# LSH attention in a language-model tower: rotations copied to SBUF, sums ahead of the hits' turn, first two fills joined

## The chip, the cores and the metric

One core of a Trainium2 chip runs the whole program. The metric is device time in microseconds (us), lower is better. Engines: PE is TensorE (PEld its weight loads), DVE is VectorE, ACT is ScalarE, POOL is GpSimd, SP issues DMAs.

## The reference

The program is a token embedding with two layers of reversible LSH attention and feed-forward, then a gated recurrence and a mixture of experts. The change touches only the attention of layer 1 (in layer 0 its input is zero):

```python
qk = (x @ Wqk).reshape(b, s, H, DH).transpose(0, 2, 1, 3)
v = (x @ Wv).reshape(b, s, H, DH).transpose(0, 2, 1, 3)
rot = jnp.einsum('bhsd,hrdk->bhrsk', qk, rots)
buckets = jnp.argmax(jnp.concatenate([rot, -rot], -1), -1)
order = jnp.argsort(buckets, axis=-1)      # tokens sorted by bucket, in chunks of 64
k = sqk / (jnp.linalg.norm(sqk, axis=-1, keepdims=True) + 1e-06)
kk = jnp.concatenate([k, jnp.roll(k, 1, axis=3)], axis=4)   # own chunk and the one before
scores = jnp.einsum('bhrcwd,bhrcud->bhrcwu', sqk, kk) / jnp.sqrt(jnp.float32(DH))
attn = jax.nn.softmax(scores, axis=-1)
out = jnp.einsum('bhrcwu,bhrcud->bhrcwd', attn, vv)         # back in token order, mean of 4 hashes
```

There are 32 sequences of 256 tokens, 8 heads of 16, 4 hashes of 64 buckets, width 128, all in float32.

## The kernel before

`attention()` runs over 8 groups of 4 sequences. Step b of a group handles one sequence: while it attends to sequence n, it prepares the windows of sequence n + 1 and hashes one sequence of the next group. Instead of sorting, the kernel makes the exponentials of all 256x256 scores of a head (`exps`, two halves t of the keys), a 0/1 matrix of chunk membership (`cn_`, turned and copied to `ctm`, `ctb`), and window masks `mt`. A **fill** (L959) is the product of `ctm` with the weighted masks `wm` into two of the PSUM banks 0 to 3; a **weighing** (L764) multiplies a fill into the exponentials `ee`. Each step has four of both, i = 0 to 3.

PSUM is shared tightly. Banks 4 to 7 hold in turn scores t0, scores t1 and the rotations (`rotate`, L884), banks 0 and 1 the fills, the hits turned (`turn_hits`) and the keys (`index`), bank 2 the window sums, denominators and `back`, bank 3 attend's and output's results.

Each engine has a hand-written instruction order; semaphores tie them. The queues in an ordinary step (b < 3), with more groups to come:

- TensorE (L988): fills 0 and 1, scores t1 of n+1, fills 2 and 3, turn_c, rotate, windows, turn_hits, sums (L935), index, attend (L972), denominators (L945), output (L981), scores t0 of n+2, back (L952).
- VectorE (L788): four weighings, `extremes` (max and min reduction of the rotations in PSUM, L676 and L677, and the winners' small instructions L678 to L684), `window_sum` (L769), `mark` (compares the rotations with the winning value, L692), `invert` (L773), `residual` (L782, L785), `spread` (L777).
- ScalarE (L1166): exp t1, take_c, take_windows, take_hits, take_keys, take_o, spread_r, exp t0 of n+2.

In step b = 2 turn_hits of the group's last sequence stands ahead of back. Step b = 3 has index of that sequence, take_keys, then on VectorE the `search` for the chunks' limits (with the residual at its point 8, the squares of the group after next at 4, guards at 1), on ScalarE `front_in`, both exps, and `take_qv`, `root` and `take_qk` of the group after next. `start_group` (L1043) then turns the chunks, prepares the first sequence, and rotates the first sequence of the group after next.

## Time and profile before

| | |
|---|---|
| time, median of 3 runs | 1693.04 us (1679.85 to 1694.76) |
| profiled execution | 1691.38 us |
| its span, first to last instruction | 1689.4 us |
| mean granted TensorE clock | 0.818 of 2.4 GHz |
| PE, DVE, ACT, POOL busy | 1206.4, 1063.7, 704.1, 416.7 us |
| layer 0, before attention | 0 to 154 us |
| attention | 154 to 1060 us |
| feed-forward, recurrence, experts | 1060 to 1689 us |

A line of the profile gives an instruction's line in the kernel, its engine, output and inputs, and the idle time of the engine just before it with what ended it. A granted clock of 1.00 is 2.4 GHz and of 0.50 is 1.2 GHz; a value between is a mix of the two over a stretch. The span is what the views show; the execution's time holds 2 us more.

### The profile page before, as it was taken

The page shows a single profiled execution, that of the slowest core. Times are in us where ns is not written, and L with a number is a line of the kernel's source. Part 1 is how long each engine was busy: PE and PEld are TensorE (multiplying, and loading weights), DVE is VectorE, ACT ScalarE, POOL GpSimd, SP SyncE. Part 2 cuts the span into 40 slices and gives each one's busy share as a digit, 9 for nine tenths or more (in the row PEclk, how much of TensorE's full clock was granted, in tenths as well). Part 3 has the DMA queues.
Part 4 walks back from the last instruction along what each step waited for, and adds up shares of the span by engine and source line. Part 5 has one row for each costly group of instructions (what it writes and reads, how often), then busy time and mean ns, then how long its engine had stood idle before and what let it go on. Part 6 is the DMA issues. An engine that isn't in the chain of part 4 may idle for free. (4 is left out here: it accounts for less than half of the span.)

```text
span 1689.4 us, 26966 instructions
## 1 busy us (share of the span) xinstructions
PE 1206.4 (71%) x10371; PEld 890.1 (53%) x10371; DVE 1063.7 (63%) x2234; ACT 704.1 (42%) x1107; POOL 416.7 (25%) x412
## 2 busy tenths in 40 slices
PE   4996568859588585785867847799795233876765
PEld 2775445546455464564645624467574113765654
DVE  3664677677767687676867754453498667555521
ACT  3663433534535355353443422444694611222221
POOL 6700000000000000000000000760243502788887
PEclk9997757868868698796887877799797555899897
DMA  7800000000000000000000000000012201333333
GB/s 80 54 4 7 0 1 2 1 1 1 1 2 2 0 2 1 2 2 1 2 1 1 2 1 1 13 0 0 10 51 67 78 6 55 52 57 66 54 56 35
DMA packets 52345, 32.59 MB, mean 19 GB/s; under 512 B 15616, under 2 KB 48384, under 8 KB 52224
## 3 DMA queue, kind: packets, MB, share of 16 engines
q0 software_dynamic: 16128, 15.02, 8.2%
q1 hardware_dynamic: 36096, 15.89, 3.5%
q8 instruction: 84, 1.38, 0.3%
q14 instruction: 37, 0.30, 0.1%
HBM read 17.00 MB, written 13.89 MB: 18 GB/s over the span
## 5 line engine op out<-in xcount | busy, mean ns | idle before, releaser
L1235 POOL CAST at_cp<-at_cn 128x128 f32<-128x128 bf16 x64 | 16.8, 297 | 907.0 <-DVE at_cn L757 708.0
L764 DVE TENSOR_TENSOR at_ee<-ps,at_ee 128x1024 f32<-128x1024 f32 x128 | 150.8, 1219 | 65.9 <-PE ps L967 64.0
L1988 ACT ACTIVATE ex_ht<-ps,ex_bs 128x256 f32<-128x256 f32 x160 | 66.8, 470 | 207.3 <-PE ps L1939 201.5
L1129 ACT ACTIVATE at_ee<-ps 128x2048 f32<-128x2048 f32 x64 | 120.1, 1877 | 75.7 <-PE ps L920 75.4
L1817 POOL DMA_INDIRECT out_dram<-ex_yw,gather_i x80 | 127.8, 1598 | 40.5 <-issue 21.9
L967 PE MATMUL ps<-at_wm,at_ctm 32*128 32x256 f32 x1024 | 109.3, 436 | 29.5 <-DVE at_wm L777 18.6
L920 PE MATMUL ps<-at_qf,at_kf 32*128 32x256 f32 x1024 | 87.6, 461 | 37.4 <-ACT at_ee L1129 22.9
L1802 POOL DMA_INDIRECT ex_xg<-expert_rows,gather_i x80 | 82.1, 1026 | 99.5 <-DVE gather_i L1852 75.4
L967 PEld LDWEIGHTS ps<-at_wm,at_ctm 32*128 32x128 f32 x1024 | 72.1, 205 | 57.1 <-DVE at_ee L764 26.7
L941 PE MATMUL ps<-at_ee,at_cp 128*32 128x256 f32 x1024 | 96.9, 544 | 5.2 <-ACT at_mt L1153 5.2
L676 DVE TENSOR_REDUCE at_hi<-ps 128x64 f32<-128x2048 f32 x32 | 73.3, 2291 | 38.4 <-PE ps L884 38.4
L1939 PE MATMUL ps<-ex_xt,ex_we 128*128 128x256 f32 x320 | 89.5, 429 | 0.0
L1952 PE MATMUL ps<-ex_we,ex_ht 128*128 128x128 f32 x640 | 86.6, 294 | 0.0
L920 PEld LDWEIGHTS ps<-at_qf,at_kf 32*128 32x128 f32 x1024 | 59.5, 221 | 47.8 <-ACT at_ee L1129 25.9
L1134 ACT ACTIVATE at_hits_t<-ps 128x2048 bf16<-128x2048 bf16 x32 | 60.1, 1877 | 58.3 <-PE ps L896 58.3
L1952 PEld LDWEIGHTS ps<-ex_we,ex_ht 128*128 128x128 f32 x640 | 83.6, 211 | 0.1
L1857 DVE COPY ex_xt<-ps 128x256 f32<-128x256 f32 x40 | 17.0, 424 | 104.7 <-PE ps L1927 104.7
L692 DVE TENSOR_TENSOR at_lt<-ps,at_lo 128x2048 bf16<-128x2048 f32 x32 | 73.0, 2281 | 3.2 <-PE ps L858 3.1
L977 PE MATMUL ps<-at_ee,at_vp 128*32 128x256 f32 x1024 | 73.1, 414 | 1.5 <-DVE at_ee L764 1.5
L677 DVE TENSOR_REDUCE at_lo<-ps 128x64 f32<-128x2048 f32 x32 | 72.9, 2279 | 0.0
L1843 DVE TENSOR_TENSOR ex_one_hot<-ps,list_lo 128x2048 bf16<-128x2048 f32 x32 | 72.7, 2283 | 0.3
L330 ACT ACTIVATE f_ht<-ps,b1c 128x512 f32<-128x512 f32 x64 | 44.0, 687 | 62.7 <-PE ps L284 62.7
(300 smaller groups left out, 2728.9 us busy)
## 6 DMA issues: line engine op xcount, KB each, us to landing
out_dram<-x SPq DMA_DIRECT2D x16, 256.0 KB, 2.3
expert_rows<-ro_xh SPq DMA_DIRECT2D x16, 256.0 KB, 2.4
ex_we<-in_ew_dram SPq DMA_DIRECT2D x16, 256.0 KB, 3.4
ex_xg<-expert_rows,gather_i POOLq DMA_INDIRECT x80, 2.5
out_dram<-ex_yw,gather_i POOLq DMA_INDIRECT x80, 3.3
x<-in_emb_dram,f_ids POOLq DMA_INDIRECT x64, 5.1
f_w<-in_W_dram SPq DMA_DIRECT2D x4, 256.0 KB, 3.4
const<-in_consts_dram SPq DMA_DIRECT2D x1, 567.5 KB
```

The source lines that it names most:

```text
L676: nc.vector.tensor_reduce(hi[:], rot, AX.X, ALU.max)
L692: nc.vector.tensor_tensor(hits, rot, lo_[:].unsqueeze(2).broadcast_to((P, 2 * XR, NK)), ALU.is_equal).then_inc(s_hit, 1)
L764: nc.vector.tensor_tensor(e2, ps[:, j:j + 2, :].rearrange("p b w -> p (b w)"), e2, ALU.mult)\
L920: ins = nc.tensor.matmul(ps[:, 4 + j, e * S:(e + 1) * S], kf[32 * j:32 * j + 32, v, e, b * S + t * P:b * S + (t + 1) * P], qf[32 * j:32 * ...
L941: ins = nc.tensor.matmul(d_ps[32 * j:32 * j + 32, :], cp[:, b % 2, t, h, :], ee[:, b % 2, t, h, :], start=(i == 0), stop=(i == 3))
L967: ins = nc.tensor.matmul(ps[:, j, e * S:(e + 1) * S], ctm[32 * j:32 * j + 32, e, t * P:(t + 1) * P], wm[32 * j:32 * j + 32, :], start=True ...
L977: ins = nc.tensor.matmul(o_ps[32 * j:32 * j + 32, :], vp_[:, u, 2 * b + t, h, :], ee[:, b % 2, t, h, :], start=(i == 0), stop=(i == 3))
L1129: nc.scalar.activation(ee[:, b % 2, t, :, :].rearrange("p h w -> p (h w)"), ps[:, 4:8, :].rearrange("p b w -> p (b w)"), ACT.Exp).then_inc ...
L1802: nc.gpsimd.indirect_dma_start(out=xg[:, n % NBUF, t, :], out_offset=None, in_=rows_dram, in_offset=bass.IndirectOffsetOnAxis(ap=gather_i[ ...
L1817: nc.gpsimd.indirect_dma_start(out=out_rows, in_=yw[:, m % NBUF, t, :], in_offset=None, out_offset=bass.IndirectOffsetOnAxis(ap=gather_i[: ...
L1939: ins = nc.tensor.matmul(ps[:, 2 + pair % 3, c % 2 * S:(c % 2 + 1) * S], we1[:, e % 2, c * P:(c + 1) * P], xt[:, n % 2, :], start=True, st ...
L1952: ins = nc.tensor.matmul(ps[:, 6 + n % 2, t * P:(t + 1) * P], ht[:, n % 2, c, t * P:(t + 1) * P], we2[:, e % 2, c, :], start=(c == 0), sto ...
```

## The change

- ScalarE copies each rotation of the groups after the first from PSUM to SBUF (`copy_rot`, into `k_tm`'s memory under the name `turned`). `extremes` and `mark` read the copy, and scores wait for the copy rather than for the mark. Since the copy overwrites `k_tm`, guards sets its column of 0.25 anew.
- The winners' small instructions leave `extremes` and stand behind window_sum; mark stands behind invert. For the first group the old form remains as `first_hash`.
- TensorE: fills 0 and 1 become `fill_first`, with the loops turned so that one pass goes over four row strips, and one signal for both. rotate goes ahead of turn_c, sums ahead of windows and turn_hits, denominators ahead of attend, index behind attend, back ahead of scores t0. The last hits' turn moves from step b = 2 into b = 3, and its index behind fills 2 and 3. In start_group the rotation goes first and scores ahead of denominators.
- ScalarE: the queue follows: copy_rot behind exp t1, spread_r ahead of take_o and take_keys, exp t0 ahead of spread_r in start_group.
- The residual stands ahead of the spread in VectorE's queue, as it did before.

```diff
-                        def extremes(g, p):
-                            m = g * GB + p
-                            link = Chain(dve, c_hash, m * K_HASH)
-                            dve.wait_ge(s_rot, m + 1)
...
+                        def extremes(g, p):
                             m = g * GB + p
+                            link = Chain(dve, c_hash, (g - 1) * (GB * K_HASH) + (p * K_HASH + 3 * GB))
+                            dve.wait_ge(s_copy, (g - 1) * GB + p + 1)
+                            nc.vector.tensor_reduce(hi[:], rsb, AX.X, ALU.max)
+                            link(nc.vector.tensor_reduce(lo_[:], rsb, AX.X, ALU.min))
+
+                        def winners(g, p):
+                            link = Chain(dve, c_hash, (g - 1) * (GB * K_HASH) + (p * K_HASH + 3 * GB + 1))
+                            link(nc.vector.scalar_tensor_tensor(out=pos_wins[:], in0=lo_[:], scalar=-1.0, in1=hi[:],
+                                                                op0=ALU.mult, op1=ALU.is_le))
+                            signs(p)
+                            nc.vector.copy_predicated(lo_[:], pos_wins[:], hi[:]).then_inc(s_lo, 1)
+
+                        def mark(g, p):
+                            dve.wait_ge(s_lo, (g - 1) * GB + p + 1)
+                            dve.wait_ge(s_ht, g * GB + p)
+                            nc.vector.tensor_tensor(hits, rsb, lo_[:].unsqueeze(2).broadcast_to((P, 2 * XR, NK)),
                                                     ALU.is_equal).then_inc(s_hit, 1)
...
                         def window_sum(n):
                             dve.wait_ge(s_d, n + 1)
+                            dve.wait_ge(s_mts, n + 1)
                             nc.vector.tensor_tensor(ws[:], d_ps, mt[:], ALU.mult).then_inc(s_xw, 1)
...
                                 window_sum(n + 1)
                                 if more:
+                                    winners(g + 1, b + 1)
+                                invert(n + 1)
+                                if more:
                                     mark(g + 1, b + 1)
-                                invert(n + 1)
                                 residual(n)
                                 spread(n + 1)
...
+                        def fill_first(n):
+                            pe.wait_ge(s_wm, n + 1)
+                            for e in range(2):
+                                for j in range(HP):
+                                    ins = nc.tensor.matmul(ps[:, j, e * S:(e + 1) * S], ctm[32 * j:32 * j + 32, e, 0:P],
+                                                           wm[32 * j:32 * j + 32, :], start=True, stop=True)
+                            ins.then_inc(s_g, 2)
...
-                            fill(n, 0)
-                            fill(n, 1)
+                            fill_first(n)
                             if b < 3:
                                 pe.wait_ge(s_exp, (n + 1) * 2 + 1)
                                 scores(n + 1, u, b + 1, 1)
                             elif more:
-                                index(g + 1, 3, 6)
-                                pe.wait_ge(s_keys, (g + 1) * GB + GB)
-                                scores(n + 1, v, 0, 0)
+                                turn_hits(g + 1, 3, 4)
                             fill(n, 2)
                             fill(n, 3)
                             if b < 3:
-                                pe.wait_ge(s_a, n * 4 + 3)
-                                turn_c(n + 1, u, b + 1)
                                 if more:
                                     pe.wait_ge(s_exp, (n + 1) * 2 + 2)
                                     rotate(g + 1, v, b + 1)
-                                windows(n + 1)
-                                pe.wait_ge(s_mts, n + 2)
-                                if more:
-                                    turn_hits(g + 1, b, 0)
+                                pe.wait_ge(s_a, n * 4 + 3)
+                                turn_c(n + 1, u, b + 1)
                                 pe.wait_ge(s_a, n * 4 + 4)
                                 sums(n + 1, b + 1)
+                                windows(n + 1)
+                                if more:
+                                    pe.wait_ge(s_mts, n + 2)
+                                    turn_hits(g + 1, b, 0)
+                                denominators(n + 1)
+                                attend(n, u, b)
                                 if more:
                                     index(g + 1, b, 0)
-                                attend(n, u, b)
-                                denominators(n + 1)
                                 output(n)
+                                back(n + 1)
                                 if b < 2:
                                     pe.wait_ge(s_exp, (n + 1) * 2 + 2)
                                     if more:
-                                        pe.wait_ge(s_hit, (g + 1) * GB + b + 2)
+                                        pe.wait_ge(s_copy, g * GB + b + 2)
                                     scores(n + 2, u, b + 2, 0)
-                                elif more:
-                                    turn_hits(g + 1, 3, 4)
-                                back(n + 1)
                             else:
                                 if more:
+                                    index(g + 1, 3, 6)
+                                    pe.wait_ge(s_keys, (g + 1) * GB + GB)
+                                    scores(n + 1, v, 0, 0)
...
                         def start_group(g, v, n, ahead, u):
+                            if ahead is not None:
+                                pe.wait_ge(s_qkf, ahead * 2 + 2)
+                                rotate(ahead, u, 0)
                             turn_chunks(g)
                             pe.wait_ge(s_c, g + 1)
                             turn_c(n, v, 0)
-                            if ahead is not None:
-                                pe.wait_ge(s_qkf, ahead * 2 + 2)
-                                rotate(ahead, u, 0)
+                            sums(n, 0)
                             windows(n)
-                            pe.wait_ge(s_mts, n + 1)
-                            sums(n, 0)
-                            denominators(n)
                             pe.wait_ge(s_exp, n * 2 + 2)
...
+                        def copy_rot(g, p):
+                            m = g * GB + p
+                            act.wait_ge(s_rot, m + 1)
+                            act.wait_ge(s_hit, m)
+                            nc.scalar.activation(turned[:].rearrange("p x w -> p (x w)"),
+                                                 ps[:, 4:8, :].rearrange("p b w -> p (b w)"), ACT.Identity).then_inc(s_copy, 1)
...
                                 exps(n + 1, b + 1, 1)
+                                if more:
+                                    copy_rot(g + 1, b + 1)
                                 take_c(n + 1)
                                 take_windows(n + 1)
                                 if more:
                                     take_hits(g + 1, b, 0)
+                                spread_r(n + 1)
+                                take_o(n)
+                                if more:
                                     take_keys(g + 1, b, 0)
-                                take_o(n)
-                                spread_r(n + 1)
```

## Rows read from the trace of the kernel before

**Rows 1.** Stretches: length; PE, PEld, DVE, ACT, POOL busy; clock; ordinary steps, then boundaries.

```profile
261.00:318.00 57.00, 51.44 (x603) 36.89 (x603) 43.05 (x49) 24.94 (x31) 0.53 (x2) 0.82 0.01 2
...
sum 387.40, PE 346.60 PEld 251.30 DVE 300.01 ACT 175.21 POOL 3.72; mean PE 49.51 PEld 35.90 DVE 42.86 ACT 25.03 POOL 0.53
...
sum 311.40, PE 183.29 PEld 128.41 DVE 210.69 ACT 140.88 POOL 9.43; mean PE 30.55 PEld 21.40 DVE 35.11 ACT 23.48 POOL 1.57
```

**Rows 2.** Stretches: two single ordinary steps, from spread to spread.

```profile
478.30:499.80 21.50, 19.19 (x201) 14.17 (x201) 14.35 (x16) 8.03 (x11) 0.53 (x2) 0.67 0.01 3
499.80:516.50 16.70, 14.72 (x201) 10.52 (x201) 14.10 (x16) 8.51 (x11) 0.00 (x0) 1.00 0.00 1
```

**Rows 3.** Timeline of a step at full clock: start, length, engine, line, operation.

```profile
499.19 1.88 ACT L1129 ACTIVATE at_ee<-ps 128x2048 f32<-128x2048 f32 x1 [0.77 <-PE ps L920]
...
500.37 1.16 PE L967 MATMUL ps<-at_wm,at_ctm 32*128 32x256 f32 x16 [0.60 <-DVE at_wm L777]
...
501.54 4.82 DVE L764 TENSOR_TENSOR at_ee<-ps,at_ee 128x1024 f32<-128x1024 f32 x4 [1.32 <-PE ps L967]
502.44 1.88 ACT L1129 ACTIVATE at_ee<-ps 128x2048 f32<-128x2048 f32 x1 [1.37 <-PE ps L920]
...
505.50 1.17 PE L884 MATMUL ps<-at_rots,at_qf 16*128 16x128 f32 x32
...
506.74 2.29 DVE L676 TENSOR_REDUCE at_hi<-ps 128x64 f32<-128x2048 f32 x1 [0.38 <-PE ps L884]
...
510.64 0.77 PEld L904 LDWEIGHTS ps<-at_hits_t,at_wkey 128*32 128x32 bf16 x8 [0.58 <-ACT at_hits_t L1134]
...
511.53 1.51 PEld L977 LDWEIGHTS ps<-at_ee,at_vp 128*32 128x32 f32 x30
...
512.34 2.28 DVE L692 TENSOR_TENSOR at_lt<-ps,at_lo 128x2048 bf16<-128x2048 f32 x1
...
513.46 0.63 PE L948 MATMUL ps<-const,at_ws 128*128 128x32 f32 x4
...
514.03 0.52 PEld L984 LDWEIGHTS ps<-at_wo,at_ot 128*128 128x128 f32 x4
...
515.00 0.36 DVE L782 TENSOR_TENSOR x<-ps,x 128x256 f32 x1
```

**Rows 4.** Groups by form in attention, then the instructions of line 656.

```profile
L1123 ACT ACTIVATE at_qf<-ps 128x2048 f32<-128x2048 f32 x6 | 11.3, 1877 | 41.6 <-PE ps L867 41.6
...
L656 DVE TENSOR_REDUCE at_nrm<-at_xh x6: 1219/1220/1220, 339.0 to 871.5; 128x64 f32<-128x1024 f32 x6
```

**Rows 5.** Stretches of line 967 alone: fills 0 and 1, then fill 2.

```profile
517.00:518.30 1.30, 1.17 (x16) 0.79 (x16) 1.00 0.00 0
519.50:520.64 1.14, 1.12 (x8) 0.69 (x8) 1.00 0.00 0
```

**Rows 6.** Timeline of a boundary, from its spread to the next.

```profile
535.46 0.42 DVE L777 TENSOR_TENSOR at_wm<-ps,at_mt 128x256 f32<-128x256 f32 x1 [0.16 <-PE ps L955]
...
538.23 0.59 ACT L1140 ACTIVATE at_keys<-ps 32x512 f32<-32x512 f32 x1 [1.39 <-PE ps L907]
538.84 3.19 ACT L1093 ACTIVATE at_xh<-x,at_nmr,rstd 128x128 f32 x8
...
555.47 1.22 DVE L656 TENSOR_REDUCE at_nrm<-at_xh 128x64 f32<-128x1024 f32 x1 [4.33 <-ACT at_xh L1106]
...
569.67 1.88 ACT L1125 ACTIVATE at_kf<-ps 128x2048 f32<-128x2048 f32 x1 [2.96 <-PE ps L867]
...
572.15 0.29 DVE L748 TENSOR_TENSOR at_chunk<-at_chunk,at_flags 128x256 bf16<-128x256 bf16 x1
...
576.61 2.29 DVE L676 TENSOR_REDUCE at_hi<-ps 128x64 f32<-128x2048 f32 x1 [2.54 <-PE ps L884]
...
587.75 0.42 DVE L777 TENSOR_TENSOR at_wm<-ps,at_mt 128x256 f32<-128x256 f32 x1 [2.71 <-PE ps L955]
```

**Rows 7.** Waits of VectorE in attention: in all, times, longest.

```profile
DVE at_ws L769 <- PE ps L941: 30.4, 15, 6.2
```

More of the change, by code:

```diff
@@ L570, in attention @@
                 k_tm = psb("k_tm", [P, TG * H, 32])
+                turned = k_tm
                 qf = psb("qf", [P, 2, 2, GT])
@@ L607, in attention @@
                                       "qk_turned", "qk_ready"))
+                s_copy, s_lo = psem("rotations_copied"), psem("winners")
                 s_rot, s_hit, s_ht, s_hts, s_key, s_keys, s_chunk, s_chT, s_c, s_cp = (
@@ L652, in _ @@
                         rot = ps[:, 4:8, :].rearrange("p j (y k) -> p (j y) k", k=NK)
+                        rsb = turned[:].rearrange("p x w -> p (x w)").rearrange("p (y k) -> p y k", k=NK)
                         def squares(g):
@@ L666, in guards @@
                             link(nc.vector.reciprocal(nrm[:, 0, :], nrm[:, 0, :]))
+                            nc.vector.memset(k_tm[:, :, DH:DH + 1], 0.25)
                             nc.vector.scalar_tensor_tensor(
@@ L811, in step @@
                                 if front:
+                                    winners(g + 2, 0)
+                                invert(n + 1)
+                                if front:
                                     mark(g + 2, 0)
-                                invert(n + 1)
                                 spread(n + 1)
@@ L823, in _ @@
                         dve.wait_ge(s_zero, 6)
-                        nc.vector.memset(k_tm[:, :, DH:DH + 1], 0.25)
                         nc.vector.tensor_copy(wkey[:].rearrange("p h x -> p (h x)"), C("key_weight")).then_inc(s_zero, 1)
@@ L830, in _ @@
                         for p in range(GB):
-                            extremes(0, p)
-                            mark(0, p, first=(p == 0))
+                            first_hash(p)
                             if p == 1:
@@ L840, in _ @@
                         window_sum(0)
+                        winners(1, 0)
+                        invert(0)
                         mark(1, 0)
-                        invert(0)
                         spread(0)
@@ L991, in step @@
                                 pe.wait_ge(s_keys, g * GB + GB)
-                            elif b < 3 and more:
+                            elif more:
                                 pe.wait_ge(s_keys, (g + 1) * GB + b)
-                            fill(n, 0)
-                            fill(n, 1)
+                            fill_first(n)
                             if b < 3:
@@ L1046, in start_group @@
                             turn_c(n, v, 0)
[L1047 to L1049 removed]
+                            sums(n, 0)
                             windows(n)
[L1051 to L1053 removed]
                             pe.wait_ge(s_exp, n * 2 + 2)
                             if ahead is not None:
[L1056 removed]
+                                pe.wait_ge(s_copy, (ahead - 1) * GB + 1)
                             scores(n + 1, v, 1, 0)
+                            denominators(n)
                             back(n)
@@ L1196, in step @@
                                     take_windows(n + 1)
+                                    exps(n + 2, 1, 0)
                                     spread_r(n + 1)
-                                    exps(n + 2, 1, 0)
                         act.wait_ge(s_zero, 2)
@@ L1215, in _ @@
                         take_qk(1, 1)
+                        copy_rot(1, 0)
                         take_c(0, first=True)
                         take_windows(0)
+                        exps(1, 1, 0)
                         spread_r(0)
-                        exps(1, 1, 0)
                         run(act, step)
```

35 lines of the change are left out of this document (18 added, 17 removed).

## The prediction

> **What bounds the kernel now.** I read the page first; its busy shares are averages over stages with different limits and name no bound, so I cut the span into stages. The diff touches only the attention stage, 154 to 1060 us. There the spread (L777) marks a step's start. An ordinary step (b = 0, 1, 2) runs from one spread to the next, 21 of them beside hash work of the next group; the boundary after b = 3 holds the search; the last group has three steps without hash work. The stretches by group [rows 1] give 387.4 us for the 21 ordinary steps (18.45 each; the first group has 57.0 us for three at a granted clock of 0.82) and 311.4 us for the six boundaries with a front. Two single steps [rows 2] show that the length follows the clock: 16.70 us at 1.00 (2.4 GHz throughout), 21.50 us at 0.67, with the same VectorE work, 14.10 and 14.35 us. At full clock VectorE has 2.6 us idle in 16.7: it is the bound, through its order written by hand. At a lower clock TensorE's work between its instructions comes on top.
>
> The timeline of the step at full clock [rows 3] gives the chain. In us after the spread's start: first two fills 0.57 to 1.73; four weighings 1.74 to 6.56; scores t1, exp until 4.52; rotate 5.70 to 6.87; max reduction 6.94; min reduction behind it; mark 12.54 to 14.82; output 14.24; residual 15.20 to 16.26; next spread 16.70.
>
> **The copy.** The reductions now read an SBUF copy of the rotations, made by ScalarE. The nearest row has the same form, PSUM to SBUF, 128x2048, Identity: 1.877 us [rows 4]. It is needed before the max reduction, so only an earlier rotation can hide it. The rotation moves ahead of the one-hot turns and their wait for the third weighing, and then needs only the second exp (4.52) and the fourth fill (issued by about 4.9). So rotate 4.95 to 6.1, copy 6.15 to 8.05, reduction at 8.05 at best instead of 6.94: +1.1, with the weighings over at 6.56 and VectorE idle 1.5. ScalarE gets 28 copies, 53 us, which as load is nothing (25 us busy of 57 in a group [rows 1]); as latency it is on the path. Do the SBUF reads pay? A reduction of 128x1024 from SBUF takes 1.220 us, and four products of 128x1024 from PSUM take 4.82 us, 1.2 each [rows 3, 4], so I take 0 for the two reductions and the mark. The Trainium skill (VectorE: DVE Perf Modes, The TRN2 errata) tabulates a fixed cost of 58 cycles from SBUF against 120 from PSUM; by it 84 instructions would save an estimated 5 us, and the rows here show no such difference. Bounds from rows: 0 to 0.07 us each (1.220 against half of 2.29).
>
> **The order behind the reductions.** Until now, after the min reduction: winners (three small instructions, 0.65), window sum 0.42, mark 2.28, invert 0.55, residual with statistics 1.06, spread; that is 5.3 us from its end (11.4) to 16.70. TensorE had attend out of the way behind the mark. Now denominators stand ahead of attend, and they wait for the window sum, which waits behind both reductions. Queued behind the denominators are attend, index, output, back and scores, and for output waits the residual, for that (in VectorE's order) the spread. From the window sum's start: sum and handover 0.48, denominators 0.57, attend 1.5 to 1.7 (loads 1.51), index 0.95, output to residual 0.97, residual to spread 1.1: 5.6 us. The mark (2.28) is hidden in this. Tail: 5.6 against 5.3, +0.3.
>
> **Scores moved behind back.** Scores t0 of the next step now start some 1.2 us after output (two blocks of the size of denominators to output, 0.57 each) instead of directly behind it, and output itself is nearer to the spread (2.0 us ahead against 2.5). Its exp ends output + 4.3, so 2.35 us into the next step, where it ended 1.27 in before. Scores t1 then run 2.4 to 3.55, exp until 5.5, rotate 5.55 to 6.75, copy until 8.65; and fill 2, queued behind scores t1, starts 3.25 rather than 3.02, the weighings end 6.85. So the reduction starts at 8.7 in steps b = 1 and 2. Step b = 0 escapes, as its exp is done in the boundary.
>
> Sum at full clock: b = 0: 8.05 + 4.55 (both reductions) + 5.6 = 18.2. b = 1, 2: 8.7 + 4.55 + 5.6 = 18.85. Mean 18.6 against 16.7.
>
> **Clock.** Before, the mean step is 18.45 - 16.7 = 1.75 above a step at full clock. Denominators, attend, index and output are now on the path, and at 1.2 GHz they cost more (TensorE's busy time of a step grows from 14.7 to 19.2 us between the steps of [rows 2]), so I take 2.3 above. New mean step 20.9, +2.45; times 21: **+51.5 us**. Bounds: no surcharge at all (+0.15 a step, +3 us); twice 2.3 (23.2, the surcharge of the step at 0.67: +100 us).
>
> **Fills joined.** Fills 0 and 1, two row strips each, take 1.17 us for 16 instructions, while one such fill alone (8) takes 1.12 [rows 5]: they run side by side now. The first weighing starts at the end of both. Joining: 0.
>
> **Boundary.** The last hits' turn and index leave step b = 2 (inside the sum above) and come behind the joined fill and fills 2 and 3. Keys end at 3.37 us after the spread now [rows 6]; then: turn 1.3 to 2.4, hits copied until 4.3, index behind fill 3 until 6.1, keys 6.75. The search may start at 6.8, 0.9 earlier, but that buys nothing: VectorE waits later for squares (start 555.47, 20.0 after the spread), whose chain is ScalarE's: keys, front_in 3.19, two exps, projections. All that is late by 6.75 - 3.37 = +3.35. The tail from the end of the search (572.44) to the spread (587.75) is 15.3 us. The rotation now goes ahead of turn_chunks, so it can start when kf is copied (571.55, 0.9 before the search ends); rotate 2.1 and copy 1.9 end 3.2 after the search, and the max reduction starts at 3.25 instead of 4.17: -0.9. The mark, 2.28, no longer stands ahead of the reciprocal: -2.3. Exp now stands ahead of spread_r, half covered: +0.9. Together -2.3, tail 13.0. Net +1.05, six times: +6.3. The boundary without a front: +1.0. The opening, without the ScalarE chain: -2.3. Last group: sums run earlier, but output behind denominators and scores behind back cost 0.9 in three steps: +2.7. The memset of k_tm's column in guards is some 0.1 us, 8 times, hidden where VectorE waits for the rows of squares; uncovered it is 0.8.
>
> Sum: 51.5 + 6.3 + 1.0 - 2.3 + 2.7 = +59. The profiled execution took 1691.4 us (span 1689.4 and 2 around it), close to the median 1693.0 of the three runs. 1691.4 + 59 = **1750 us**.
>
> **Rivals.** (1) The clock pays it back. If TensorE stays at full clock through the steps, they are 18.6 us against 18.45, the boundaries' +7.3 and the last group's 2.7 remain less 2.3: about 1702 us, no difference to speak of. For it: sums directly behind the fills close the gap in which TensorE waits for windows copied to SBUF. Against it: a new gap of 2 us between turned hits and denominators. 0.14. (2) Faster: the copy is hidden and the hash work no longer holds PSUM, with VectorE's wait for the sums (30.4 us in 15 places [rows 7]) as the place. If the max reduction still started with the weighings' end, steps would lose nothing; then b = 2 gives back 0.9 seven times, the tails of boundary and opening 2.3 eight times, and a third of those 30 us goes: -35, 1656 us. It decides if copies end by 6.6 us after the spread; the second exp ends at 4.52, and rotate plus copy are 3.05 us by rows, so at full clock they can't, and only in steps at 1.2 GHz, where weighings end later too, is it near. 0.08. (3) TensorE falls to 1.2 GHz for most of each step because of the new gap: 23.2 us a step, 1800 us or more. 0.10. (4) Joining over four strips pays. Had the first two fills run one after the other, the join would save up to 1.1 us in 32 steps, 35 us: 1715. The rows of 1.17 and 1.12 us speak against it. 0.03. The Trainium skill (TensorE: Matmul & The Clock Gate, Part 3) has 3.07 times the rate for four row strips over one; here four strips were busy already.
>
> **Numbers.** My forecast, +59 with the copy and the denominators on the path, has 0.65. Its own range is 1715 to 1795. The range for 8 in 10 takes in rival 1 and the lower part of rival 3: 1700 to 1800. This kernel's measurement can tell about 1% from no change. Slower by over 1%: 0.65 + 0.10 + 0.03 = 0.78; within 1%, rival 1: 0.14; faster, rival 2: 0.08.
>
> **What would show it.** The max reduction starts 8.0 to 8.8 us after the spread in steps at full clock, released by ScalarE's copy, with VectorE idle 1.5 to 2 us before it. VectorE idles before the residual, released by output. 21 ordinary steps take about 440 us. Take_keys of b = 3 ends near 6.8 and squares start about 23.4 after the spread. The first weighing still starts 1.74 after the spread. Fills, sums and attend keep their durations at equal clock. I am wrong if the reduction still starts near 7.0, if the steps are under 18 us, or if the clock in the steps differs from 0.86 by more than 0.1.

## The result, and the profile after

The changed kernel takes 1767.82 us (median of 4 runs, 1766.83 to 1771.35) against 1693.9 us for the one before (median of 4, 1679.85 to 1697.37). The ratio is 1.0456, with a 95% interval of 1.0396 to 1.0517: it is slower by 74 us. The forecast was 1750 us, in a range of 1700 to 1800.

The stretches of the attention stage, from the start of one spread to the next, in us. These are the groups of [rows 1], with what lies around them:

| stretch | before | after | forecast of the difference | measured |
|---|---|---|---|---|
| up to the first spread | 261.0 | 260.7 | -2.3 | -0.3 |
| 21 ordinary steps | 387.4 | 444.3 | +51.5 | +56.9 |
| 6 boundaries with a front | 311.4 | 328.7 | +6.3 | +17.3 |
| boundary without a front | 37.2 | 41.9 | +1.0 | +4.7 |
| last three steps | 48.8 | 50.8 | +2.7 | +2.0 |
| behind the last spread | 643.6 | 642.9 | 0 | -0.7 |

The stretches of the kernel after, as [rows 2] has them of before (length; PE, PEld, DVE, ACT, POOL busy; granted clock): a step b = 1, a step b = 2, and three stretches of 2 us inside the latter.

```profile
637.44:658.00 20.56, 16.03 (x209) 10.80 (x201) 14.08 (x18) 10.28 (x11) 0.00 (x0) 0.92 0.00 1
658.00:678.60 20.60, 15.29 (x193) 10.04 (x185) 14.07 (x18) 10.28 (x11) 0.00 (x0) 0.92 0.01 2
...
670.00:672.00 2.00, 0.38 (x4) 0.39 (x4) 1.93 (x5) 1.46 (x1) 0.00 (x0) 1.00 0.00 0
672.00:674.00 2.00, 2.00 (x27) 1.14 (x30) 1.79 (x3) 0.42 (x1) 0.00 (x0) 0.67 0.03 8
674.00:676.00 2.00, 2.00 (x20) 1.05 (x13) 0.99 (x1) 0.38 (x1) 0.00 (x0) 0.50 0.00 0
```

VectorE's own work is what it was, 14.1 us against 14.10 and 14.35 [rows 2]. It idles 6.5 us of a step. All the b = 1 and b = 2 steps but the last group's are now 20.5 to 20.6 us long, where they took 16.5 to 19.4. The b = 0 steps, right behind a boundary, take 20.6 to 24.5, where they took 17.7 to 21.5. The timeline of the step from 658.00, which answers to [rows 3] (start, length, engine, line, operation, idle time before it and what ended it):

```profile
661.54 1.88 ACT L1165 ACTIVATE at_ee<-ps 128x2048 f32<-128x2048 f32 x1 [1.27 <-PE ps L947]
...
663.48 1.17 PE L911 MATMUL ps<-at_rots,at_qf 16*128 16x128 f32 x32 [0.18 <-ACT at_ee L1165]
...
664.72 1.88 ACT L1160 ACTIVATE at_k_tm<-ps 128x2048 f32<-128x2048 f32 x1 [1.29 <-PE ps L911]
...
666.62 2.29 DVE L702 TENSOR_REDUCE at_hi<-at_k_tm 128x64 f32<-128x2048 f32 x1 [1.89 <-ACT at_k_tm L1160]
...
668.48 1.06 PE L923 MATMUL ps<-at_identb,at_lt 128*128 128x128 bf16 x16 [0.55 <-ACT at_mt L1189]
668.83 2.28 DVE L703 TENSOR_REDUCE at_lo<-at_k_tm 128x64 f32<-128x2048 f32 x1
...
671.14 0.42 DVE L793 TENSOR_TENSOR at_ws<-ps,at_mt 128x256 f32<-128x256 f32 x1
...
671.62 0.63 PE L975 MATMUL ps<-const,at_ws 128*128 128x32 f32 x4 [2.07 <-DVE at_ws L793]
...
672.18 3.21 PE L1009 MATMUL ps<-at_ee,at_vp 128*32 128x256 f32 x32
...
675.17 1.49 PE L931 MATMUL ps<-at_hits_t,at_wkey 128*32 128x256 bf16 x8
...
676.70 0.71 PE L1016 MATMUL ps<-at_wo,at_ot 128*128 128x128 f32 x4
...
677.57 0.42 DVE L806 TENSOR_TENSOR x<-ps,x 128x256 f32 x1 [2.58 <-PE ps L1016]
```

Read it as a chain. The rotation waits for the second exp, the copy for the rotation, and the max reduction for the copy: it starts 8.62 us after the spread, where it started 6.94 after it. The hits are turned by 669.54, and TensorE then has nothing it may do until the window sum is there: the denominators stand next in its queue, and they wait 2.07 us. Right behind this pause the granted clock falls from 1.00 to 0.50, and attend, now behind the denominators, runs into it: 3.21 us. It is so in all 21 ordinary steps: the pause is 2.05 to 2.14 us long, and attend behind it takes 2.75 to 3.64 us, where it takes 1.93 at full clock in the kernels below. Index, output and the residual queue behind it, and VectorE waits 2.58 us for output.

The groups by form in the attention stage (count, busy us and mean ns, idle time before them); L676, L677 and L692 were their lines before, with 2291, 2279 and 2281 ns:

```profile
L702 DVE TENSOR_REDUCE at_hi<-at_k_tm 128x64 f32<-128x2048 f32 x28 | 64.0, 2286 | 40.0 <-ACT at_k_tm L1160 39.8
L703 DVE TENSOR_REDUCE at_lo<-at_k_tm 128x64 f32<-128x2048 f32 x28 | 63.7, 2275 | 0.0
L715 DVE TENSOR_TENSOR at_lt<-at_k_tm,at_lo 128x2048 bf16<-128x2048 f32 x28 | 62.4, 2228 | 0.0
...
L1160 ACT ACTIVATE at_k_tm<-ps 128x2048 f32<-128x2048 f32 x28 | 52.6, 1877 | 41.1 <-PE ps L911 41.1
...
L806 DVE TENSOR_TENSOR x<-ps,x 128x256 f32 x24 | 10.2, 424 | 95.9 <-PE ps L1016 95.9
```

VectorE now waits 39.8 us for the copies: 1.9 in each of the 14 steps b = 1 and 2, 1.1 to 1.8 in the steps b = 0, 0.5 or less in the boundaries. It waits 95.9 us for output ahead of the 24 residuals of this form, where the same group had 15.7 before.

In a boundary (timeline, spread at 678.60; in [rows 6] the keys end 3.36 us and the squares start 20.0 us after the spread):

```profile
681.33 1.88 ACT L1170 ACTIVATE at_hits_t<-ps 128x2048 bf16<-128x2048 bf16 x1 [3.94 <-PE ps L923]
...
685.02 0.59 ACT L1176 ACTIVATE at_keys<-ps 32x512 f32<-32x512 f32 x1 [1.81 <-PE ps L934]
685.63 3.19 ACT L1122 ACTIVATE at_xh<-x,at_nmr,rstd 128x128 f32 x8
...
692.79 3.64 PE L1009 MATMUL ps<-at_ee,at_vp 128*32 128x256 f32 x32
...
703.34 1.22 DVE L659 TENSOR_REDUCE at_nrm<-at_xh 128x64 f32<-128x1024 f32 x1 [3.98 <-ACT at_xh L1135]
...
732.14 0.42 DVE L801 TENSOR_TENSOR at_wm<-ps,at_mt 128x256 f32<-128x256 f32 x1 [0.66 <-PE ps L982]
```

The keys end 7.0 us after the spread, 3.65 later than before. What stands behind them in ScalarE's queue is late with them, and the squares start 24.7 after the spread.

### The profile page after: what moved, and what is told of

It reads as the page before. It is cut to its first block and busy times, and to the rows that moved or that the text cites. A ratio compares the mean times of both kernels' runs of the same rounds, so it can differ in the third digit from the quotient of the medians.

```text
span 1769.3 us, 27038 instructions
## 1 busy us (share of the span) xinstructions
PE 1222.8 (69%) x10371; PEld 883.7 (50%) x10371; DVE 1058.2 (60%) x2241; ACT 753.5 (43%) x1135; POOL 414.4 (23%) x412
## 5 line engine op out<-in xcount | busy, mean ns | idle before, releaser
L1275 POOL CAST at_cp<-at_cn 128x128 f32<-128x128 bf16 x64 | 16.5, 293 | 987.1 <-DVE at_cn L780 838.2
L1009 PE MATMUL ps<-at_ee,at_vp 128*32 128x256 f32 x1024 | 101.1, 562 | 1.3 <-DVE at_ee L787 1.3
L702 DVE TENSOR_REDUCE at_hi<-at_k_tm 128x64 f32<-128x2048 f32 x28 | 64.0, 2286 | 40.0 <-ACT at_k_tm L1160 39.8
L806 DVE TENSOR_TENSOR x<-ps,x 128x256 f32 (+1 forms) x32 | 13.6, 424 | 121.7 <-PE ps L1016 121.7
L968 PE MATMUL ps<-at_ee,at_cp 128*32 128x256 f32 x1024 | 77.7, 455 | 9.0 <-DVE at_ee L787 4.8
L999 PE MATMUL ps<-at_wm,at_ctm 32*128 32x256 f32 x512 | 68.8, 418 | 3.8 <-DVE at_ee L787 3.7
L1160 ACT ACTIVATE at_k_tm<-ps 128x2048 f32<-128x2048 f32 x28 | 52.6, 1877 | 41.1 <-PE ps L911 41.1
L1979 PEld LDWEIGHTS ps<-ex_xt,ex_we 128*128 128x128 f32 x320 | 64.7, 213 | 8.7
```

Source lines behind the costliest of these rows:

```text
L968: ins = nc.tensor.matmul(d_ps[32 * j:32 * j + 32, :], cp[:, b % 2, t, h, :], ee[:, b % 2, t, h, :], start=(i == 0), stop=(i == 3))
L999: ins = nc.tensor.matmul(ps[:, j, e * S:(e + 1) * S], ctm[32 * j:32 * j + 32, e, P:2 * P], wm[32 * j:32 * j + 32, :], start=True, stop=True)
L1009: ins = nc.tensor.matmul(o_ps[32 * j:32 * j + 32, :], vp_[:, u, 2 * b + t, h, :], ee[:, b % 2, t, h, :], start=(i == 0), stop=(i == 3))
L1979: ins = nc.tensor.matmul(ps[:, 2 + pair % 3, c % 2 * S:(c % 2 + 1) * S], we1[:, e % 2, c * P:(c + 1) * P], xt[:, n % 2, :], start=True, st ...
```

## The experiments

The kernel with a filled pause and the last two of the list add matmuls whose results nobody reads; no kernel leaves anything out. The ratio of each is to runs of the kernel before on the same chip, the stretches are from its own trace (us):

| kernel | time | ratio to before | 21 steps | 6 boundaries |
|---|---|---|---|---|
| before | 1693.9 | 1 | 387.4 | 311.4 |
| after | 1767.8 | 1.0456 | 444.3 | 328.7 |
| copy alone | 1751.3 | 1.0359 | 439.7 | 318.7 |
| after, no copy | 1691.8 | 1.0003 | 380.2 | 315.5 |
| after, attend first | 1698.7 | 1.0044 | 383.6 | 322.2 |
| after, pause filled | 1733.2 | 1.0252 | 411.1 | 325.3 |
| join alone | 1689.8 | 1.0002 | 390.4 | 312.0 |
| after, hits back | 1741.3 | 1.0281 | 448.2 | 306.8 |
| start's order alone | 1676.0 | 0.9932 | 389.1 | 288.8 |
| after, mended | 1674.7 | 0.9933 | 388.3 | 295.5 |
| proposal | 1648.7 | 0.9754 | 383.9 | 276.1 |
| proposal, search earlier | 1647.1 | 0.9740 | 381.2 | 274.1 |
| proposal, turns filled | 1664.9 | 0.9853 | 385.2 | 289.4 |
| proposal, tail filled | 1638.6 | 0.9697 | 377.0 | 273.1 |

### The copy alone, and the change without it

Only the copy goes into the kernel before. ScalarE takes it behind take_c, and all queues keep their order:

```diff
+                                src = rsb
+                                dve.wait_ge(s_copy, (g - 1) * GB + p + 1)
...
+                            nc.vector.tensor_reduce(hi[:], src, AX.X, ALU.max)
...
-                                        pe.wait_ge(s_hit, (g + 1) * GB + b + 2)
+                                        pe.wait_ge(s_copy, g * GB + b + 2)
...
                                 take_c(n + 1)
+                                if more:
+                                    copy_rot(g + 1, b + 1)
                                 take_windows(n + 1)
```

> The kernel before, with the rotations copied to SBUF by ScalarE, the reductions and the mark reading the copy, and scores waiting for the copy; every queue keeps the order of before, the copy stands behind take_c. My theory (the copy's latency is on VectorE's path in every ordinary step): the max reduction starts 8.5 to 9 us after the spread instead of 6.94, steps of about 20.3 us instead of 18.45, boundaries 1.5 to 2 us longer, together 1690 + 21 x 1.9 + 11 = about 1740 us. Rival (the copy is covered, the loss comes from the order of TensorE's queue): 1690 to 1700 us.

It measured 1751.3 us, 1.0359 [1.0325, 1.0394]: this one edit brings four fifths of the loss, 11 us more than expected. The 21 steps take 52.3 us more. The path is the expected one, with VectorE idle 2.32 us ahead of the max reduction, which starts 8.88 us after the spread in the step from 630.92. But the copy does something else too. take_windows stands behind it in ScalarE's queue, so TensorE waits ahead of the hits' turn:

```profile
639.80 2.29 DVE L684 TENSOR_REDUCE at_hi<-at_k_tm 128x64 f32<-128x2048 f32 x1 [2.32 <-ACT at_k_tm L1138]
...
640.17 1.89 PE L903 MATMUL ps<-at_identb,at_lt 128*128 128x128 bf16 x16 [1.83 <-ACT at_mt L1167]
...
641.98 3.64 PE L948 MATMUL ps<-at_ee,at_cp 128*32 128x256 f32 x32
...
645.77 0.42 DVE L777 TENSOR_TENSOR at_ws<-ps,at_mt 128x256 f32<-128x256 f32 x1 [0.84 <-PE ps L948]
```

```profile
640.00:642.00 2.00, 1.83 (x19) 1.64 (x19) 2.00 (x1) 0.04 (x1) 0.00 (x0) 0.50 0.03 8
```

The clock falls to 0.50 in this pause of 1.83 us. The sums take 3.64 us behind it, where they take 1.93 at full clock, and the window sum waits 0.84 us for them. In all 21 steps the pause is 1.83 to 1.98 us and the sums take 3.25 to 3.64. So a copy opens a pause on TensorE in this order of the queues as well, at another place and with attend ahead of the denominators. How the 52 us divide between the late reduction and the clock was not tested here.

The other way round, in the kernel after with the copy taken out:

```diff
-                            dve.wait_ge(s_copy, (g - 1) * GB + p + 1)
-                            nc.vector.tensor_reduce(hi[:], rsb, AX.X, ALU.max)
+                            dve.wait_ge(s_rot, m + 1)
+                            nc.vector.tensor_reduce(hi[:], rot, AX.X, ALU.max)
...
-                            if ahead is not None:
-                                pe.wait_ge(s_copy, (ahead - 1) * GB + 1)
-                            scores(n + 1, v, 1, 0)
                             denominators(n)
                             back(n)
+                            if ahead is not None:
+                                pe.wait_ge(s_hit, ahead * GB + 1)
+                            scores(n + 1, v, 1, 0)
```

> The changed kernel without the copy: reductions and mark read PSUM again, scores wait for the mark, and in start_group denominators and back go ahead of scores and spread_r ahead of the exponential; all else of the new order stays. My theory: the max reduction starts 6.9 us after the spread, the gap of TensorE ahead of the denominators shrinks from 2.1 to 0.4 us, and with it attend is at full clock; 20.55 - 1.75 = 18.8 us a step or less, 1768 - 37 - 8 = about 1720 us. If the clock stays as in the changed kernel: 1725 to 1735. Rival (the order alone makes the loss): above 1750 us.

In start_group spread_r goes ahead of exp again, too. 1691.8 us, 1.0003 [0.9981, 1.0024], less than the 1720 that I had expected: without the copy the new order of a step costs nothing. Its steps b = 1 and 2 take 17.0 to 17.2 us. TensorE still pauses ahead of the denominators, for 1.2 to 1.4 us and not for 0.4 as expected, but in none of the 21 steps does attend take more than 1.93 us behind it. One such step with its pause, and the forms in that kernel, whose reductions and mark read PSUM:

```profile
615.73:632.75 17.02, 13.54 (x193) 9.37 (x185) 14.09 (x17) 8.52 (x10) 0.00 (x0) 1.00 0.01 2
```

```profile
627.44 0.63 PE L975 MATMUL ps<-const,at_ws 128*128 128x32 f32 x4 [1.23 <-DVE at_ws L793]
```

```profile
L702 DVE TENSOR_REDUCE at_hi<-ps 128x64 f32<-128x2048 f32 x28 | 64.1, 2289 | 0.0
L703 DVE TENSOR_REDUCE at_lo<-ps 128x64 f32<-128x2048 f32 x28 | 63.9, 2281 | 0.0
L715 DVE TENSOR_TENSOR at_lt<-ps,at_lo 128x2048 bf16<-128x2048 f32 x28 | 62.4, 2228 | 0.0
```

With the same order around them, the copy's readers gain 3, 6 and 0 ns an instruction. The mark's 53 ns against before are no effect of SBUF: from PSUM it has the same 2228 here.

### The pause on TensorE: attend put into it, and idle work put into it

```diff
-                                denominators(n + 1)
                                 attend(n, u, b)
+                                denominators(n + 1)
```

> The changed kernel with attend ahead of the denominators in the ordinary steps and in those of the last group; nothing else differs. My theory: attend then fills TensorE's gap of 2.1 us ahead of the denominators, output follows the index some 2.5 us earlier, and only VectorE's own work (winners, reciprocal, mark, residual) is left behind the window sum: 18.2 to 18.6 us a step, 1768 - 21 x 2.1 = about 1722 us. Rival (VectorE's mark is the bound there, not TensorE's queue): 1755 to 1768 us.

One line moved in the kernel after brings back 69 us: 1698.7 us, 1.0044 [1.0019, 1.007]. That is 23 us more than expected; the expectation counted the pause alone and not the clock. The copy is still there, and VectorE still waits 1.65 us for it in the step b = 2 shown here. But this step has a full clock:

```profile
621.11:638.63 17.52, 13.70 (x185) 9.20 (x185) 13.98 (x17) 10.17 (x11) 0.00 (x0) 1.00 0.01 2
```

Attend both left the path and kept the clock. To tell these apart, the same pause was filled with 28 products of the rotation once more, which nobody reads, with attend staying behind the denominators:

```diff
                                     turn_hits(g + 1, b, 0)
+                                    pe.wait_ge(s_copy, g * GB + b + 2)
+                                    again(g + 1, v, b + 1)
                                 denominators(n + 1)
```

> The changed kernel with seven eighths of a rotation's matmuls (28 of 32 in fp32 halves times two) run once more in TensorE's gap ahead of the denominators, into the banks whose copy is done; their results are overwritten unread. It adds work and takes none away. My theory (attend and index run at 1.2 GHz because TensorE pauses 2.1 us before them): granted clock 1.00 in the ordinary steps instead of 0.92, attend 1.9 instead of 3.2 us and index 1.05 instead of 1.5, 20.55 - 1.6 = 18.9 us a step, 1768 - 30 = about 1738 us. Rival (the clock falls whatever stands in the gap, or the gap's matmuls delay the denominators): 1768 us or more.

1733.2 us, 1.0252 [1.0205, 1.03]: 35 us faster than after, for 28 products more in a step (each is two instructions in the trace). Stretch and timeline of a step b = 2:

```profile
641.00:659.92 18.92, 15.38 (x249) 11.02 (x241) 14.08 (x17) 10.29 (x11) 0.00 (x0) 1.00 0.01 2
```

```profile
652.48 1.84 PE L920 MATMUL ps<-at_rots,at_qf 16*128 16x128 f32 x56
...
654.62 0.63 PE L983 MATMUL ps<-const,at_ws 128*128 128x32 f32 x4 [0.30 <-DVE at_ws L793]
...
655.18 1.93 PE L1017 MATMUL ps<-at_ee,at_vp 128*32 128x256 f32 x32
656.94 1.04 PE L939 MATMUL ps<-at_hits_t,at_wkey 128*32 128x256 bf16 x8
```

The idle time ahead of the denominators is 0.30 us instead of 2.07. Attend takes 1.93 us instead of 3.21, index 1.04 instead of 1.49. So a step b = 2 falls in three parts: 20.6 with the pause, 18.9 with its clock kept (1.7 for the clock), 17.5 with attend off the path (1.4, less than attend's 1.93: 0.4 of it is the reduction, which starts 8.22 us after the spread instead of 8.63, and ahead of the residual VectorE now idles no more), 17.0 without the copy (0.5). The steps b = 0 are another matter: with the pause filled they still take 18.45 to 22.4 us, 20.5 on the mean against 22.3 in the kernel after, and only the first of them has a clock of 1.00.

The Trainium skill (TensorE: Matmul & The Clock Gate, A second HAM failure mode) tells of a kernel whose TensorE idles briefly between groups of matmuls, so often that the clock swings between its two levels. The rows agree, with attend as the gauge: 2.75 to 3.64 us behind a pause of 2.05 to 2.14 us, 1.93 behind one of 1.2 to 1.4 (without the copy) or of 0.30 (filled).

### The joined fills

```diff
-                            fill(n, 0)
-                            fill(n, 1)
+                            fill_first(n)
```

> The kernel before with one edit: the first two fills of a step are issued as one group of matmuls over four row strips, the residual staying where it was. Theory (the two fills already ran two strips at a time, and they stand under the exp of the next tile): no change, 1686 to 1696 us, within 0.3%; the four-strip fill takes about as long as the two did. Rival (the join pays): the fill gets about half as long, the step 0.5 us shorter in 27 places, 1677 us. Rival (the join costs, by holding two buffers of PSUM at once): over 1700 us.

1689.8 us against 1690.1, 1.0002 [0.9981, 1.0023]. The joined fill takes 1.15 us in the kernel after, the two took 1.16 and 1.17 [rows 3, 5]. No gain shows, within 0.2%.

### The late hits' turn

```diff
-                                turn_hits(g + 1, 3, 4)
+                                index(g + 1, 3, 6)
+                                pe.wait_ge(s_keys, (g + 1) * GB + GB)
+                                scores(n + 1, v, 0, 0)
...
                                 output(n)
+                                if b == 2 and more:
+                                    turn_hits(g + 1, 3, 4)
                                 back(n + 1)
```

> The kernel after with one edit undone: the last hits' turn and the index load of a group go back to their old places in the third step, ahead of the closing part, so that nothing of them stands in the boundary. Theory (the late hits' turn holds the boundary's keys back): keys 3.4 us after the last weighing again where the kernel after has 7.0, squares at 20 to 21 us where it has 24.5, each boundary 3 to 4 us shorter, the third steps 0 to 1 us longer, in all 1742 to 1752 us against 1768. Rival (the boundary waits for the residual load or the search, whatever the keys do): boundaries within 1 us of 54.8, total 1763 to 1772 us.

The index and the next group's first scores go back ahead of fills 2 and 3 with it, so the run prices the three together. 1741.3 us, 1.0281 [1.0244, 1.0318], 27 us less than after. Keys end at 3.43, squares start at 18.5 to 21.2, six boundaries take 21.9 us less and the one without a front 5.3 less (36.6), while the 21 steps take 3.9 more.

### The order of start_group alone

```diff
+                            if ahead is not None:
+                                pe.wait_ge(s_qkf, ahead * 2 + 2)
+                                rotate(ahead, u, 0)
                             turn_chunks(g)
...
+                            sums(n, 0)
                             windows(n)
-                            pe.wait_ge(s_mts, n + 1)
-                            sums(n, 0)
                             denominators(n)
+                            back(n)
```

> The kernel before with the new order of a step and without the copy: the rotation issued first, the sums ahead of the windows' work, denominators and closing part ahead of the next scores, the inverse ahead of the mark. Theory (the order itself shortens the tail of a step where no copy opens a gap on TensorE): the tail behind the last search falls from 15.3 to 11 to 12 us, boundaries 48 us against 51.9, ordinary steps 17.5 to 18.5 against 18.45, total 1660 to 1672 us. Rival (the order costs the clock also without the copy, since TensorE stands idle until the reductions are done): ordinary steps over 20 us, total over 1720 us.

On VectorE the inverse goes ahead of the mark there. 1676.0 us, 0.9932 [0.9897, 0.9966]. The expectation speaks of the new order of a step; the edit has only that of start_group, and the ordinary steps were left as before (389.1 us), so its rival on them is tested by the kernel without the copy and not here. Tails, from the end of the search to the spread, fall from 15.3 to 12.45, the six boundaries by 22.6 us. Some 17 of these are the tails; the rest lies ahead of them, where the squares start 18.4 us after the spread in five boundaries of six and in three of six before. The median lies above what I expected, 1660 to 1672; its runs reach from 1666.6 to 1684.0, and the profiled one has a span of 1666.7. This is the part of the change that pays, by 0.7%. Which of its moves does it was not tried.

### Both moves undone, and a proposal

The kernel after, copy included, with attend ahead of denominators and the hits' turn back in its place:

> The kernel after, copy and all, with two of its moves undone: attend stands ahead of denominators, and the last hits' turn and its index stand where they did before. Theory (what the change loses is TensorE's pause behind the turned hits and the late keys in the boundary; the two are independent): the gains measured singly add up, 69 us for attend and 27 for the hits' turn, 1767.8 - 69 - 27 = 1672 us; steps 17.5, boundaries 50 to 51.5. Rival (the turn takes up again the gap in which the copy now lies): steps b = 2 over 18.5, total 1685 to 1695 us.

1674.7 us, 0.9933 [0.9907, 0.996]. The two gains add up: 1672 were expected. The steps b = 2 take 18.2 to 18.4, 0.7 to 0.9 more than with attend first alone. The proposal leaves the copy out too. It has the steps of the kernel after without the copy, the hits' turn behind back in step b = 2, and front_in in two halves that ScalarE takes in steps b = 1 and 2:

```diff
+                                if front and b:
+                                    front_in(g + 2, (b - 1,))
```

> A proposal: the kernel after without the copy, with denominators and closing part ahead of the next scores, the last hits' turn in the third step, and the first load of the boundary split in halves into the second and third step. Theory (the copy costs the steps and the late hits' turn costs the boundaries): steps near 17 to 18.5 us, keys 3.4 to 4.6 us after the last weighing, squares at 17 us, boundaries 46 to 48 us, total 1650 to 1665 us. Rival (the halves and the turn only move into the steps): steps 1 to 1.5 us longer, total 1680 to 1692 us.

1648.7 us, 0.9754 [0.9714, 0.9794], which beats both kernels. Squares start 17.3 after the spread, boundaries take 45.2 to 47.9. Taking out the copy and putting the turn back were worth 76 and 27 us singly, which would give 1665; no run has the halves of front_in alone. Moving squares and guards earlier in the search:

> The same proposal, with the boundary's squares two places earlier and the guards of the search behind its second bit. Theory (the search begins as soon as its first keys are there): each boundary 4 to 5 us shorter than in the proposal, total 1625 to 1638 us. Rival (the search is bound by VectorE's own work and begins no earlier): within 0.5% of the proposal.

1647.1 us, 0.9740 [0.9709, 0.977]: a miss. The search does end 3.3 to 3.5 us earlier (30.8 to 31.0 after the spread, not 34.3), but the tail behind it grows from 10.9 to 13.6 up to 14.3 to 15.8, since the chunks' turn stands behind the rotation in TensorE's queue, and the rotation waits for ScalarE's copy of the turned keys, which ends 1.3 to 2.4 us behind the search.

Steps b = 0 of the proposal take 19.3 to 22.4 us, where b = 1 and 2 take 17.0 to 17.2 (one 18.9). Two kernels tried to keep the clock from falling in a boundary, with products of the identity with itself where TensorE idles, 48 ahead of the turn of the queries and 14 behind each of the two turns:

```diff
                                     project(g + 2)
-                                    turn_qk(g + 2)
+                                    busy(48)
+                                    turn_qk(g + 2, 14)
```

> The proposal with unread matmuls put in where TensorE stands idle in a boundary (48 ahead of the turns of queries, 14 between the turns, 14 behind them, each a 128x128 float32 product into a bank whose contents nobody reads any more). In the proposal the granted clock is 0.50 to 0.73 over most of the tail and the first 8 us of the step b = 0, which takes 19.3 to 22.4 us, where b = 1 and 2 take 17.0. Theory (idle TensorE ahead of the tail costs its clock, and the clock costs the steps): steps b = 0 fall to 17 to 18 us, tails to 10.5 to 11.5, in all 1615 to 1635 us. Rival (the clock has nothing to do with these gaps): within 0.5% of the proposal's 1649. Rival (the added matmuls get in the way of the turns): boundaries 1 to 2 us longer, no gain in all.

1664.9 us, 0.9853 [0.979, 0.9915], so it lost some 16 us to the proposal. The group of 48 took 10.88 us at a granted clock of 1.00: I had taken 0.23 us each for the price at half clock, and it is that at full clock. The reductions of the tail started 39.5 us after the spread instead of 35.7 to 38.1. With 22, 6 and 6, and with 12 more spread over the pauses of the tail:

> The proposal with unread matmuls of 0.23 us each in TensorE's gaps, this time no more than a gap holds (22 ahead of the turns of queries, 6 between the turns, 6 behind them) and also in the tail behind the search, where the clock fell in the first such run: 1 ahead of the sums, 7 behind the windows, 3 behind denominators, 1 behind back. Theory (the low clock of the steps b = 0 comes from TensorE's pauses in the tail, 2.0 and 1.1 us): tails of 10.9 to 11.5 us, steps b = 0 of 17 to 18.5 instead of 19.3 to 22.4, in all 1618 to 1635 us against 1649. Rival (the clock of those steps is not set there): steps b = 0 stay at 19 to 22, total 1640 to 1655 us.

1638.6 us, 0.9697 [0.964, 0.9755], the lowest median. Its interval overlaps that of the proposal (0.9714 to 0.9794), so the 10 us between them are likely and not shown. Tails are 10.3 to 11.7, about as expected. But of seven steps b = 0 three are at full clock (17.7 to 18.1), two take 19.6, and two 22.4 and 22.5, so the time lies above the 1618 to 1635 expected. The trace shows where the last two lose. This is the first fill of the one whose spread is at 459.40:

```profile
463.36 2.09 PE L996 MATMUL ps<-at_wm,at_ctm 32*128 32x256 f32 x16 [2.68 <-issue]
```

It starts 3.96 us after the spread, where the other five start 1.1 after it, and the profile shows nothing for which TensorE waited. The same two steps (third and fifth group) start their first fill late in the kernels before and after too, 1.4 and 1.5 us after the spread before and 2.4 and 3.0 after, where the others start 0.5 to 0.6 after it. Why TensorE idles there stays open.

## Why the prediction was right, and where it was off

- **Reduction behind the copy.** Forecast: 8.7 us after the spread in steps b = 1, 2, VectorE idle 1.5 to 2 ahead of it. Measured: 8.62 and 1.89, released by the copy; over all such steps 8.6 to 8.9.
- **Steps at full clock.** Forecast: 18.2 for b = 0 and 18.85 for b = 1, 2. The kernel with the pause filled shows them at a clock of 1.00: 18.45 (one step of seven) and 18.9. The sum of the copy, the tail and the moved scores was right, within 0.3 us. But the steps b = 0, which were to "escape" and be the shortest, are the longest of the kernel after, 22.3 on the mean.
- **Clock surcharge, "I take 2.3 above".** 21.16 less the mean of 18.45, 18.9 and 18.9 is 2.4. The size was right, and partly by luck, as its cause was not what I had written. I carried over a kernel whose steps run at a mixed clock anyway. In fact every step loses the clock at the same place, by the "new gap of 2 us" that I had listed under rivals 1 and 3. Filling this pause takes 33 us out of the 21 steps, 1.6 of the 2.4. The other 0.8 stay with the pause filled. They lie mostly in the steps b = 0 (one step b = 2 at a clock of 0.84 has the rest), which have a granted clock of 0.75 to 0.84 in the kernel after, and two of which start their first fill late. So rival 3's mechanism is the true one, only for 3 to 4 us of a step and not for most of it. The tail of 5.6 us that I worked out was 7.5 (671.14 to 678.60), and with the pause filled it is 5.8 (654.14 to 659.92): the rest is the clock.
- **SBUF reads.** I took 0; it is 3 to 6 ns in 2.28 us for the reductions and nothing for the mark. The 5 us that I had worked out from the Trainium skill's fixed costs (VectorE: DVE Perf Modes, The TRN2 errata) do not show in these rows: 84 instructions gain 0.3 us.
- **Boundary: "All that is late by +3.35", net +1.05.** This is the term that was mis-sized: it measured +2.9 each. The keys end at 7.01 (6.75 forecast) and the mean tail is 13.1 (13.0 forecast). But the squares went from 19.6 to 24.7 after the spread, on the mean of six: +5.1. I had worked from one boundary with squares at 20.0; three of six had 18.4. Now all six are at 24.4 to 24.8. In the boundary shown attend takes 3.64 us, where it took 2.55 in that of [rows 6]: the granted clock is 0.50 in the four us around it, against 0.71. That this is where the rest of the delay comes from is argued from the rows and not tested.
- **Boundary without a front: +1.0.** Measured +4.7. Nothing of ScalarE's front stands there to wait for, so the keys' delay of 3.65 goes through to the end of the search (30.7 after the spread, 26.4 before); putting the turn back gave 5.3.
- **Opening: -2.3.** Its tail fell by 2.8 (15.5 to 12.7), but the first search ended at 248.0 instead of 245.5. Two kernels whose opening up to there is that of before, the copy alone and the join alone, have 244.9 and 248.3, so this is scatter.
- **Last group +2.7 and join 0.** Measured +2.0 and 0.
- **Rivals.** That the clock pays the rest back (1702) takes a kernel without the pause; with attend first it is 1698.7. That the copy is hidden (1656) fell with 1.1 to 1.9 us of waiting in each step, and that the join pays (1715) with the kernel that has the join alone.

In sum the forecast of +59 was +80 in the profiled executions and +74 between the medians; of the difference of 21 us 11 are in the six boundaries, 5 in the steps, 4 in the boundary without a front and 2 in the opening, less 1 in what follows them.

## What to carry to other kernels

Before a wait is put ahead of long work in TensorE's queue, ask what TensorE does meanwhile: the pause costs its own length, that of the work now behind it, and the clock in which this work runs. Look also at what stands behind new work in its own engine's queue: with the copy alone TensorE waited 1.8 us and more for take_windows. A copy to SBUF that frees PSUM was no help here, where the copy's reader is the bottleneck engine: it brought it 3 to 6 ns and a wait of 1.9 us. Cost a move in every place where the queue is used: what was harmless in the steps cost 3 to 5 us in each boundary, and the part that paid (the new order of start_group) could be had alone.

## What the runs showed of the hardware that was not expected

Work that computes nothing made a kernel faster by 35 us, 2%, as it stood in a pause of TensorE of 2.07 us per step. A pause of 1.2 to 1.4 us at the same place, in the kernel without the copy, left the clock at 1.00 in all 14 steps b = 1 and 2. In the proposal 46 products of the identity per boundary gave 10 us, a gain that is not clear of the noise, while 76 of them, too long for their gaps, cost it 16. How few would do was not tried. A reduction of 128x2048 float32 takes the same time from SBUF and from PSUM within 0.3% (2286 and 2289 ns, 2275 and 2281).
